# Query and key projections written transposed, rotated chunk by chunk, with a re-planned order

**Trace summary.** How to read it: one execution, slowest core, us unless ns; L and a number is a source line. 1 busy time by engine, 2 the same in 40 slices (tenths; PEclk the granted TensorE clock), 3 DMA queues, 4 the chain that set the end, 5 groups by cost and what they waited for, 6 DMA issues and landing times.

```text
span 2414.8 us, 36047 instructions
## 1 busy us (share of the span) xinstructions
PE 2254.6 (93%) x12664; PEld 1220.6 (51%) x12664; DVE 1464.6 (61%) x3257; ACT 1183.2 (49%) x2273; POOL 506.3 (21%) x646
## 2 busy tenths in 40 slices
PE   6688898999999999999899999989898999999998
PEld 5455554545455455555555555545443444444443
DVE  6767787857667576787877778777752221221222
ACT  5465677645556465565666666576861101011010
POOL 4433323212312122131312222122220000000000
PEclk8699898999999999999999999999999999999999
DMA  5000324312313123231413133243323000000000
GB/s 179 1 1 19 104 82 164 103 47 72 117 42 114 35 58 120 80 108 53 144 53 112 54 106 116 78 122 98 100 61 97 0 18 0 14 5 5 13 1 18
DMA packets 135122, 163.59 MB, mean 68 GB/s; under 512 B 41616, under 2 KB 96912, under 8 KB 134672
## 3 DMA queue, kind: packets, MB, share of 16 engines
q1 hardware_dynamic: 134944, 161.29, 21.7%
HBM read 94.51 MB, written 53.35 MB: 61 GB/s over the span
## 4 chain that ended last, share of the span: by engine, by line
PE 76%; DMA 6%; DVE 6%; ACT 4%; SPq 3%; issue 2%; POOL 1%; ACTq 0%; POOLq 0%; DVEq 0%
PE ps L1505 15%; PE ps L1443 10%; PE ps L1516 7%; PE ps L1413 7%; PE ps L1397 7%; PE ps L1422 5%; PE ps L1458 5%; PE ps L1367 3%; PE ps L1286 3%; DMA scr_q<-big 3%; PE ps L1372 3%; PE ps L1467 2%; PE ps L1490 2%; PE ps L1378 1%; DVE peaks L2086 1%
## 5 line engine op out<-in xcount | busy, mean ns | idle before, releaser
L2086 DVE TENSOR_REDUCE peaks<-ps 128x4 f32<-128x512 f32 x960 | 625.0, 681 | 220.3 <-PE ps L1367 91.3
L1697 ACT ACTIVATE big<-ps 128x512 f32<-128x512 f32 x960 | 551.5, 603 | 362.7 <-PE ps L1397 252.9
L1901 POOL TENSOR_SCALAR_AFFINE_SELECT big<-big 128x512 f32<-128x512 f32 x384 | 248.3, 660 | 1010.6 <-ACT big L1697 1010.2
L1505 PE MATMUL ps<-xt,big 128*128 128x512 f32 x896 | 390.1, 593 | 2.8 <-issue 2.8
L1397 PE MATMUL ps<-big 99*128 99x512 bf16 (+3 forms) x1536 | 347.5, 305 | 23.5 <-ACT big L1697 18.2
L1443 PE MATMUL ps<-big,xt 128*128 128x512 f32 (+1 forms) x768 | 295.7, 497 | 0.5 <-DVE peaks L2086 0.2
L1505 PEld LDWEIGHTS ps<-xt,big 128*128 128x128 f32 x896 | 168.8, 190 | 209.3 <-issue 208.2
L1413 PE MATMUL ps<-big,vs 128*32 128x512 f32 (+3 forms) x3072 | 247.7, 450 | 11.5 <-POOL big L1901 8.2
L1786 ACT ACTIVATE t<-ps 128x512 f32<-128x512 f32 x56 | 33.5, 598 | 457.6 <-PE ps L1505 457.6
L1686 ACT ACTIVATE ps<-cbf 128x512 f32<-128x512 bf16 x384 | 230.8, 605 | 37.3 <-DVE peaks L2086 31.5
L2142 DVE SCALAR_TENSOR_TENSOR t<-rest,t 128x512 f32<-128x512 f32 x56 | 38.7, 691 | 280.4 <-PE ps L1505 276.8
(11 more groups left out here) (225 smaller groups left out, 2906.2 us busy)
## 6 DMA issues: line engine op xcount, KB each, us to landing
big<-scr_q SPq DMA_DIRECT2D x96, 384.0 KB, 4.1
scr_q<-big SPq DMA_DIRECT2D x48, 384.0 KB, 2.9
scr_q<-big SPq DMA_DIRECT2D x48, 256.0 KB, 3.1
recb<-scr_sums SPq DMA_DIRECT2D x96, 128.0 KB
big<-scr_k SPq DMA_DIRECT2D x48, 192.0 KB, 3.3
big<-in_ffn_gu SPq DMA_DIRECT2D x14, 512.0 KB, 6.2
scr_q<-big SPq DMA_DIRECT2D x48, 128.0 KB, 3.2
ctxt<-ots SPq DMA_DIRECT2D x192, 32.0 KB
```

What stands on the lines that cost most here:

```text
L1505: mm = pe.matmul(bank_of(kind, n, m), wgu[:, m // 2, c, way, m % 2 * P:(m % 2 + 1) * P], xt[:, c, :], start=(c == 0), stop=(c == DC - 1))
L1697: act.activation(probs[:, i * S:(i + 1) * S], bank_of("exp", g, i), ACT.Exp, scale=1.0 / 16 if attn_of(n) == 1 else 0.25).then_inc(made["p ...
L1901: pool.affine_select(block_, block_, [[0, GQ], [1, P]], ALU.is_ge, zero, base=0, channel_multiplier=-1).then_inc(made["cut"], 1)
L2086: dve.tensor_reduce(to, blocks, AX.X, ALU.max, negate=True).then_inc(made["negmax"], 1)
```

**Starting point.**

- time, median of 3 runs: 2406.73 us (2395.95 to 2408.65)
- profiled execution, its own time: 2416.49 us
- its span in the trace: 2414.8 us
- mean granted TensorE clock: 0.963
- TensorE busy: 2254.6 us, 93%
- VectorE busy: 1464.6 us, 61%
- ScalarE busy: 1183.2 us, 49%
- GpSimd busy: 506.3 us, 21%
- TensorE's share of the chain of waits: 76%
- DMA moved: 163.59 MB

**Computes.**

```python
qkv = x @ w_qkv + b_qkv              # q: 32 heads x 16, k: 8 x 16, v: 8 x 16; bias in the first attention only
q, k = rope(q), rope(k)              # x1*cos - x2*sin, x2*cos + x1*sin
scores = where(causal, q @ k.T * scale, -inf)
ctx = softmax(scores) @ v
out = ctx @ w_dense + b_dense        # then residual, layer norm, feed-forward
```

**Modification.** The projection product swaps its operands: the weights of one chunk are held and all 512 tokens stream, so that the bank has the chunk's rows on partitions and tokens along the bank, and the transposes of `r` go. Values are projected apart, as 16 products of 128 columns into one bank. Each chunk is rotated by itself: ScalarE copies the two halves of the bank crosswise into `r` (`swap`), VectorE multiplies the bank with cosines (`cosine`) and `r` with sines and adds (`rope`). The rotary tables are transposed on TensorE soon after their load and copied by ScalarE to `cs`, once for the first attention and once for the second and third. The move of the softmax sums is issued before the four moves of the head values, with a semaphore of its own. The durations and landing times assumed for transfers in the ordering are other numbers, and five more kinds of bank use may precede a masked score bank.

```diff
 def prepared(n):
     items = [(0.45, ("xt", "a", n, c)) for c in range(DC)]
-    for j in range(TJ):
-        for half in range(2):
-            for c in range(DC):
-                items.append((0.86 if half == 0 else 0.43, ("proj", n, j, half, c)))
...
-    return items + [(0, i) for i in late] + [(0.45, ("chunk", n, c)) for c in CHUNKS]
+    for nth, c in enumerate(CHUNKS):
+        if nth == 2:
+            items += [(0.9, ("vproj", n, j)) for j in range(TJ)] + [(0, ("vals", n))]
+        items += [(0.86, ("proj", n, c, k)) for k in range(DC)] + [(0, ("chunk", n, c))]
+    return items
...
     if kind == "shio":
-        return [("SP", "shift_out", k, 700), ("SP", "shift_in", k, 700)]
+        return [("SP", "shift_out", k, 350), ("SP", "shift_in", k, 400)]
...
-        return [("SP", "nums", k, 2500), ("DVE", "rec", k, 330), ("SP", "recs", k, 700), ("SP", "recb", k, 700)] + scaled
+        return [("SP", "sums", k, 650), ("SP", "heads", k, 2500), ("DVE", "rec", k, 330), ("SP", "recs", k, 400),
+                ("SP", "recb", k, 600)] + scaled
...
-        return [("PE", "chunk", k, TURN), ("ACT", "hi", k, ROWS_ACT), ("DVE", "rest", k, ROWS_DVE),
-                ("ACT", "mid", k, 660), ("POOL", "lo", k, 1250), ("SP", "cw", k, 2000)]
+        return [("ACT", "swap", k, 1250), ("DVE", "cosine", k, 730), ("DVE", "rope", k, 1450), ("ACT", "hi", k, ROWS_ACT), ("DVE", "rest", k, ROWS_DVE),
+                ("ACT", "mid", k, 660), ("POOL", "lo", k, 1250), ("SP", "cw", k, 1600)]
...
-LANDS = {"load_ffn1": 8000, "cw": 2300, "shift_out": 2000, "shift_in": 2000, "keys": 3000, "queries": 3400, "nums": 2300, "recs": 2000, "recb": 2300, "load_proj": 6200,
+LANDS = {"load_ffn1": 8000, "cw": 2300, "shift_out": 2000, "shift_in": 2300, "keys": 3300, "queries": 3800, "sums": 3500, "heads": 3500, "recs": 2200, "recb": 4500, "load_proj": 6200,
...
-            def project(n, j, half_, c):
...
-                mm = pe.matmul(bank_of("proj", n, j, half_)[:, 0:hi - lo], xt[:, c, j * P:(j + 1) * P], wp[:, c, lo:hi],
-                               start=(c == 0), stop=(c == DC - 1))
+            def project(n, c, k):
...
+                mm = pe.matmul(bank_of("proj", n, c), wp[:, k, c * P:(c + 1) * P], xt[:, k, :], start=(k == 0), stop=(k == DC - 1))
...
-            def turn_chunk(n, c):
-                pe.wait_ge(made["rope"], counted("rope", n, TJ - 1))
-                bank = bank_for("chunk", n, c)
-                turn_tiles(bank, lambda j: r[:, j, c * P:(c + 1) * P]).then_inc(made["chunk_full"], 1)
+            def project_values(n, j):
...
+                for k in range(DC):
+                    mm = pe.matmul(bank_of("vproj", n)[:, j * P:(j + 1) * P], xt[:, k, j * P:(j + 1) * P], wp[:, k, QK:QKV],
+                                   start=(j == 0 and k == 0), stop=(k == DC - 1), skip_group_check=True)
...
+            def turn_tables(A):
+                pe.wait_ge(rope_in, 16 * A)
+                bank = bank_for("tabs", A)
+                turn_tiles(bank, lambda j: ropet[:, j].rearrange("p w k -> p (w k)")).then_inc(made["tabs_full"], 1)
...
+            def swap(n, c):
...
+                bank = bank_of("proj", n, c)
...
+                act.activation(r[0:64, c, :], bank[64:P], ACT.Copy)
+                act.activation(r[64:P, c, :], bank[0:64], ACT.Copy).then_inc(made["swap"], 1)
...
+            def cosines(n, c):
...
+                if attn_of(n) == 1:
+                    dve.scalar_tensor_tensor(t1[:], bank, bias_c[:, c:c + 1], cs[:, 0, :], ALU.add, ALU.mult).then_inc(made["cosine"], 1)
+                else:
+                    dve.tensor_tensor(t1[:], bank, cs[:, 0, :], ALU.mult).then_inc(made["cosine"], 1)
+
+            def rotate(n, c):
+
+                dve.wait_ge(made["cosine"], counted("cosine", n, c))
+                then(dve.tensor_tensor(r[:, c, :], r[:, c, :], cs[:, 1, :], ALU.mult))
+                dve.tensor_tensor(r[:, c, :], r[:, c, :], t1[:], ALU.add).then_inc(made["rope"], 1)
```

More of the change, by code:

```diff
@@ L103, in side_work @@
     if before >= 0:
-        first = first[:-len(CHUNKS)] if after < NIT else []
-        rest = [[(0.45, ("chunk", after, c))] for c in CHUNKS] if after < NIT else [[]] * len(CHUNKS)
         for j in range(TJ):
             first += [(0.86, ("dense", before, j, c)) for c in range(DC)]
-            first += [(0, ("y", "d", before, j))] + rest[j]
-        first += [(0, ("ln", "d", before))] + rest[TJ]
+            first += [(0, ("y", "d", before, j))]
+        first += [(0, ("ln", "d", before))]
     spread(14 if n == NIT - 1 else 1, 46, first)
@@ L258, in pieces @@
     if kind == "proj":
-        return [("PE", kind, k, columns((512, 256)[k[2]], 1.68))]
+        return [("PE", "proj", k, columns(512, 1.68))]
+    if kind == "vproj":
+        return [("PE", "vproj", k, 920)]
+    if kind == "tabs":
+        return [("PE", "tabs", k, TURN), ("ACT", "rotations", k, 2500)]
     if kind in ("inx", "qx"):
@@ L433, in order_of @@
     if name == "ot":
-        return [("pv_full", (n, 1))] + ([("nums", (n - 1,))] if n else [])
-    if name == "nums":
+        return [("pv_full", (n, 1))] + ([("sums", (n - 1,)), ("heads", (n - 1,))] if n else [])
+    if name == "sums":
+        return [("ot", k)] + ([("recs", (n - 1,))] if n else [])
+    if name == "heads":
         free = heads_free(n // 8) if n % 8 == 0 else None
-        return [("ot", k)] + ([free] if free else []) + ([("recs", (n - 1,))] if n else [])
+        return [("ot", k)] + ([free] if free else [])
     if name == "rec":
-        return [("nums", k)]
+        return [("sums", k)]
     if name == "recs":
@@ L464, in order_of @@
     if name == "proj":
+        behind = [("vproj_full", (n,))] if k[1] == CHUNKS[-1] and k[2] == 0 else []
+        return [("xt", ("a", n, DC - 1)), ("load_proj", (attn_of(n),))] + behind
+    if name == "vproj":
         return [("xt", ("a", n, DC - 1)), ("load_proj", (attn_of(n),))]
[L466 to L473, removed]
-    if name == "rope":
[L475 to L482, removed]
+    if name in ("vadded", "vfilled"):
+        return [("vproj_full", k), ("begin", ())] + ([("pv_full", (8 * n - 9, 1))] if n >= 2 else [])
+    if name == "tabs":
+        return [("load_rope", k)]
+    if name == "rotations":
+        return [("tabs_full", k)] + ([("rope", (NB - 1, CHUNKS[-1]))] if n == 2 else [])
+    if name == "swap":
+        late = [("y_full", ("f", n - 3, TJ - 1))] if k[1] == CHUNKS[1] and n >= 3 and attn_of(n - 3) < 3 else []
+        return [("proj_full", k)] + ([("rest", (n - 1, k[1]))] if n else []) + late
+    if name == "cosine":
+        before = chunk_before(n, k[1])
+        return [("proj_full", k), ("swap", k), ("rotations", (min(attn_of(n), 2),)), ("rope", before) if before else ("begin", ())]
+    if name == "rope":
+        return [("cosine", k)]
     if name == "gate":
@@ L730, in needs @@
                 before = self.slot_before.get(k)
-                out = [("chunk_full", k)] + ([("cw", before)] if before else [])
+                out = [("rope", k)] + ([("cw", before)] if before else [])
             elif name == "rest":
@@ L747, in unit @@
             return "max", k
-        if name == "proj":
-            return name, k[:3]
+        if name == "vproj":
+            return name, k[:1]
         if name == "pv":
             return name, k[:1]
-        if name in ("dense", "gate", "up", "down", "base", "gate3", "up3", "down3"):
+        if name in ("proj", "dense", "gate", "up", "down", "base", "gate3", "up3", "down3"):
             return name, k[:2]
@@ L759, in whole @@
         kind, k = unit
-        return kind in ("max", "exp", "gate", "up", "down", "dense", "base") or kind == "proj" and k[2] == 0
+        return kind in ("max", "exp", "gate", "up", "down", "dense", "base", "proj", "vproj", "f", "qm", "last")
     @staticmethod
@@ L767, in released @@
             return "hx", k
[L768 to L769 removed]
+        if kind == "vproj":
+            return values(k[0]), k
         if kind in ("dense", "down", "base", "last", "down3"):
@@ L877, in put @@
             plan.extend(("load_gu", k) for k in range(2, M3 // 2))
-        if kind == "proj" and item[1] in (3, 7) and item[2:] == (TJ - 1, 1, DC - 1):
+        if kind == "proj" and item[1] in (3, 7) and item[2:] == (CHUNKS[-1], DC - 1):
             plan.append(("load_proj", attn_of(item[1]) + 1))
-        if kind == "rope" and item[1:] == (3, TJ - 1, 1):
-            plan.append(("load_rope", 2))
+        if kind == "chunk" and item[1:] == (3, CHUNKS[-1]):
+            plan.append(("tabs", 2))
         if kind == "y" and item[1] in "df" and item[2] in (3, 7) and item[3] == TJ - 1:
@@ L961, in program @@
                    "experts": bias_ys[:, 1, :]}
[L962 to L966, removed]
+        a = sb("a", [P, D], F32)
+        t1 = sb("t1", [P, S], F32)
+        t2 = sb("t2", [P, S], F32)
+        r = sb("r", [P, CH, S], F32)
+        flat_r = r[:].rearrange("p c t -> p (c t)")
```

(103 more changed lines are left out.)

138 lines of the change are left out of this document (69 added, 69 removed).

**Effect.** The edit saved 2.7% of the run time.

The kernel takes 2344.02 us, the median of four runs (2339.58 to 2345.0), against 2407.69 us for the kernel before (four runs, 2395.95 to 2413.18). The ratio is 0.973, with a 95% interval of 0.9702 to 0.9759: 64 us less, where 33 were forecast.

What follows compares the result with a forecast made beforehand. TensorE was taken to bound the kernel: 34 us of transposes and the re-formed projections save 32 to 43 us, less about one for table transposes and a few microseconds of ScalarE waits, giving 2374 us, range 2348 to 2406.

Steps and rivals of the forecast that it cites:

- The direction: Whole kernel: faster by over 0.5%, chance 0.77; within 0.5%, 0.13; slower, 0.10.
- the first mechanism: On TensorE in the changed stretch: columns it no longer streams come off the end, 32 to 43 us in all.
- the term for TensorE's waits: On TensorE: a few microseconds more waiting for ScalarE; earlier sums and new landing times move waits it hardly shows.
- TensorE sets the time in the passes: From 900 to 1200 us TensorE is busy 289 of 300 us, VectorE 222, ScalarE 183, so TensorE sets the time.
- The removed transposes are worth 34 us: On TensorE, 240 of the 304 transposes of `r` go; the row gives 43.2 us for 304, so 34 us.
- The new projections take 293 to 304 us: On TensorE, 512-column products take 235 to 245 us and 128-column ones 58, against 302 us before.
- The swaps cost ScalarE 72 us: Two half-copies for each of 60 chunks at full price, 72 us; less dropped fills, about 40 us more on ScalarE.
- Waits for ScalarE will eat into the gain: At the score products TensorE already waited 15 us for ScalarE's exponentials; a few microseconds more would reduce the gain.
- The earlier sums and new landing times move waits that TensorE hardly shows: In the transfers' order and plan: the moved waits hardly show on TensorE; no size was given.

Runs made afterwards that it cites:

- the projections alone: The kernel after with the sums' move put back behind the values' and the plan's old transfer durations and landing times: 2386.28 us, ratio 0.9914.
- The order alone: The kernel before with only the earlier move of the sums and the plan's new transfer durations and landing times: 2419.81 us, ratio 1.0051.

**Why the prediction was wrong.**

The forecast was 2374 us, a gain of 33, with 2348 as the lower bound; measured were 2344.0 us against 2407.7, a gain of 64. The direction and the first mechanism were right. The step that failed is the term for TensorE's waits: the prediction expected a few microseconds more of them from ScalarE's new work and nothing from the earlier sums and the new landing times. The runs showed some 30 us less instead (an estimate: the 64 us, less 29.5 for the transposes and about 4 for the projections and the tables).

The main cause of the outcome has two parts, by the medians about equal. Between the two profiled executions, which are 77 us apart, the second part is the larger.

- **TensorE's work.** With 240 dummy transposes added to the kernel after, as many as the change removed, it took 2373.5 us: the transposes are worth 29.5 us. The projections themselves went from 301.9 to 296.0 us of TensorE's busy time. This is the part that was forecast.
- **TensorE's waits and the clock behind them.** Between the end of the first and of the last pass, TensorE's idle time fell from 58.0 to 31.5 us and its time at the 1.2 GHz level from 58.0 to 13.7 us. The score products, untouched by the change, got cheaper with it (122.2 to 117.2 us for those of 384 columns).

Point by point:

- *TensorE sets the time in the passes.* Right: with the transposes' work put back TensorE was busy 29.4 us longer in the passes and the kernel took 29.5 us more.
- *The removed transposes are worth 34 us.* Right in mechanism, somewhat too large. The measured worth is 29.5 us; a row's busy time counts overlap with the products beside it (36.9 us in the row of the 240 that were put back).
- *The new projections take 293 to 304 us.* 296.0 measured. The 512-column products cost the old 0.51 us a record, at the dear end, and the 128-column products came to 49.9 us, not 58.
- *The swaps cost ScalarE 72 us.* 74.7 measured: half the partitions cost as much as all of them. On balance ScalarE is busy 55 us more where about 40 were forecast. *Waits for ScalarE will eat into the gain.* This failed. TensorE's 15 us of waiting for ScalarE's exponentials before one form of the score products fell to 0.2 all the same. The prediction took the wait as a sign of ScalarE's load. It was about one blocked instruction a pass: the copy into one of the two slots for a chunk's split parts, held up 1.3 to 2.9 us because the slot's transfer to DRAM had not ended, with the exponentials behind it in order. In the kernel before, the five chunks were transposed together after all rotations: from a first part to the one two chunks on, which needs the same slot, a pass left 11.7 us (median). Now a chunk's product, rotation and split follow each other, 18.7 us are left, and the wait is gone. With the new projections alone, without the new order, these are 18.7 us too and the wait is gone as well.
- *The earlier sums and new landing times move waits that TensorE hardly shows.* This is the step that cost most: the term was put at nothing. On the new projections they were worth 42 us (2386.3 with the projections alone, 2344.0 with all); on the old ones they cost 9 (2419.8 against 2410.4). Keeping the earlier sums but not the plan's new durations and landing times gave 2366.0, so both contribute. What they changed there is mostly where VectorE's split of the maxima into bf16 parts falls, which TensorE then transposes. Its four small operations take 0.19 us each alone and 1.1 to 1.2 us beside GpSimd's bias additions, and TensorE then waits up to 3.1 us for the result. It is not the number of slow operations that tells (over 0.6 us, of 192: 21 in the kernel before, 40 with the projections alone, 18 with the whole change) but whether a whole split meets the additions. All four operations are slow in four splits of the kernel before, in seven with the projections alone and in none with the whole change, where two splits have three; TensorE's wait for the split is 12.2, 26.1 and 4.5 us. A split with one slow operation cost TensorE 0.7 us at most, mostly nothing. With those additions cut to 8 columns and the order kept, the projections alone fell by 28 us, from 2386.3 to 2358.1, and the kernel before by 21.6, to 2389.2.

The Trainium skill's page "SBUF — State Buffer", section "Who interferes with whom", says that a VectorE instruction with two SBUF inputs, or a cast in a two-port mode, and a GpSimd instruction that reads SBUF shut each other out for a whole instruction. The trace agrees: the split's operations there start and end 1.2 us apart, the length of one bias addition, where they take 0.19 us alone. No run shows which mode the casts run in; they were as slow there as the other two.

The two kinds of wait explain why neither half of the change shows its worth. The projections alone lost the slot's wait and doubled the split's (12.2 to 26.1 us). The order alone lost the split's and doubled the slot's wait for exponentials (16.3 to 36.3 us). A third slot in the kernel before, which also made the simulation order the engines anew, took the slot's wait away and gained nothing (2416.8 against 2410.4): the split's wait grew from 12.2 to 24.3 us. With both gone, on the old projections with three slots, the new order and the bias additions cut, the time fell to 2368.3.

The clock adds to such a wait. In the kernel before, each of the 13 spells at 1.2 GHz in these eleven passes begins within 5 us behind an idle gap of TensorE of 0.6 to 3.1 us; in the kernel after three spells are left, behind gaps of 0.6 to 1.9 us. Not every gap is followed by one: one of 3.1 us in the kernel before was not.

What stays open: of the 42 us between the projections alone and the whole change, the collision with GpSimd was worth 28 when it was cut in the one order; the other 14 were not taken apart, and VectorE's own wait for the sums' transfer, 55.6 us there and 20.7 after, may hold a part. Why in the final order no whole split meets the bias additions was not traced further: it is where the plan put them. The bias additions were not cut in the kernel after; of its 18 slow split operations 10 lie beside them and 8 beside GpSimd's subtraction that makes a chunk's third part (128x512, 1.15 us), so that one now collides too.

**What to carry to other kernels.**

When a saturated engine waits for another one now and then, follow the other engine's timeline back to the instruction that was blocked before reading the wait as load: a queue in order hands one late transfer or one slow neighbour on to everything behind it. Where two such waits feed the same stream, taking one away may gain nothing, so a part that measures as nothing or worse alone can still be half of the gain. Look for small VectorE operations with a waiter on TensorE that run beside long GpSimd operations, and place one of them elsewhere (here they were only shortened; no run moved one). Look for chains of them: a single slow one hardly cost anything, four in a row cost TensorE about 3 us.

**What the hardware showed that was not expected.**

- A 128x32 cast or subtraction of VectorE took 0.19 us alone and 1.1 to 1.2 us beside GpSimd's 128x512 additions of 1.24 us: a sixfold price, though the two engines work on different tiles.
- TensorE was busy 96% of the time in the eleven passes of the kernel before, and still idle gaps of 0.6 to 3.1 us were followed by 13 spells at the 1.2 GHz level, 58.0 us in all. In the kernel after it was 98%, with three spells and 13.7 us.
- A ScalarE copy of 64 partitions of 512 columns (589 to 594 ns) costs the same as one of 128 partitions (597 ns).
